# The last layer's setup rescheduled: routing, gathers and half the gate projection moved around a serial block inverse

## The diff under test

The order and the placing of work of the last layer change, on all four engines:

- PE projects keys before queries. Both parts of `keep_clock` before the row loop and the one behind the chunks go. Only the key gather stays ahead of the row loop. The gathers of q and v, the query products, the products `crow` and the turned keys come beside it, the first half of the gate projection stands in the block turn between rows 15 and 16, and the transposes of `perm` stand behind the block turn. The second half of the gate projection stands behind the chunks. The second half of the value projection stands between decay rows.
- DVE ranks the raw logits rather than their softmax; `perm` is built from the two positions of each token (two operations for each half of the tokens, four before). The per-expert masking of values comes after the permutation and is 20 columns wide, not 68.
- POOL takes over the softplus series and the inverse roots (a power of -0.5 rather than ACT's square root and DVE's reciprocal), and the low part of the values; `POOLED`, the heads whose `AT` POOL makes, goes from 6 to 4, and DVE makes the others.
- At the end each half of the tokens is normalised and gated by itself, and the second half's turn stands in the middle of the first half's output projection.

The core of the diff:

```diff
-        POOLED = 6
+        POOLED = 4
...
+            x_a, s_a, s2, pl, sp_ = (dl[:, i, :, :] for i in (0, 4, 5, 6, 7))
+            eab = dl[:, 2, 0, :].rearrange("p (o e) -> p o e", o=1).to_broadcast([P, NC, HEADS])
+            def series(k):
+                link(g.tensor_scalar(pl, pl, 1.0 / k, None, ALU.add))
+                link(g.tensor_tensor(pl, pl, s2, ALU.mult))
+            def inverse_root(ss, n):
+                g.wait_ge(S["squares"], n)
+                g.tensor_tensor(ss[:, :], ss[:, :], mhalf[:, :], ALU.pow).then_inc(S["roots"], 1)
+            g.wait_ge(S["aabs"], 2)
+            link(g.tensor_tensor(s2, s_a, s_a, ALU.mult))
+            link(g.tensor_scalar(pl, s2, 1.0 / 17, None, ALU.mult))
+            for k in (15, 13, 11):
+                series(k)
+            inverse_root(hmx, 1)
+            for k in (9, 7, 5, 3):
+                series(k)
+            link(g.tensor_scalar(pl, pl, 1.0, None, ALU.add))
+            link(g.tensor_tensor(pl, pl, s_a, ALU.mult))
+            link(g.tensor_scalar(pl, pl, 2.0, None, ALU.mult))
+            link(g.tensor_scalar(sp_, x_a, 0.0, None, ALU.max))
+            link(g.tensor_tensor(sp_, sp_, pl, ALU.add))
+            g.wait_ge(S["decay_exp"], 2)
+            link(g.tensor_tensor(sp_, sp_, eab, ALU.mult))
+            g.tensor_scalar(vals[:, :, 8:16], sp_, -1.0, -200.0, ALU.mult, ALU.max).then_inc(S["vals"], 1)
+            inverse_root(hsum, 2)
...
             for h in range(POOLED):
                 g.wait_ge(S["scan"], h + 1)
                 g.wait_ge(S["kkb"], h + 1)
                 g.tensor_tensor(at_head(h), MT[:, h, :].rearrange("p (c t) -> p c t", c=PC),
                                 kkb[h % 2].rearrange("p (c t) -> p c t", c=PC), ALU.mult).then_inc(S["at_pool"], 1)
+            g.wait_ge(S["hi"], 3)
+            g.tensor_tensor(split[:, 3, :], T_c[:, :], split[:, 2, :].bitcast(F32), ALU.subtract).then_inc(S["lo_v"], 1)
+            g.wait_ge(S["adj1_tile"], ET)
+            g.memset(Xf[0:B, :, B:2 * B], 0.0).then_inc(S["zeroed"], 1)
+            g.wait_ge(S["lo"], 2)
+            g.memset(T_a[:, :], 0.0).then_inc(S["zeroed"], 1)
...
+            for c in range(NC):
+                g.wait_ge(S["squares"], 3 + c)
+                g.tensor_tensor(hsum[:, c * HEADS:(c + 1) * HEADS], hsum[:, c * HEADS:(c + 1) * HEADS],
+                                mhalf[:, 0:HEADS], ALU.pow).then_inc(S["roots"], 1)
...
                     last.then_inc(S["sm_ps"], 1)
-                proj_chunk(fm(F_a), U_DQ, bank[4 - c], "dq_ps", c)
+                proj_chunk(fm(F_a), U_DK, bank[4 - c], "dk_ps", c)
...
-            proj_tm(fm(F_a), U_DV, bank[7], bank[0], "dv_ps")
+            proj_tm(fm(F_a), U_DQ, bank[5], bank[6], "dq_ps")
+            proj_chunk(fm(F_a), U_DV, bank[7], "dv_ps", 0)
...
             last.then_inc(S["vals_ps"], 1)
-            keep_clock(1, 16)
...
+            def value_half(ks):
+                for k in ks:
+                    last = mm(bank[0][:, :], fm(F_a)[:, k, P:2 * P], wslot(U_DV)[:, k, :], start=(k == 0),
+                              stop=(k == FC - 1))
+                return last
+            pe.wait_ge(S["hi"], 1)
+            pe.wait_ge(S["lo"], 1)
+            pe.wait_ge(S["silu"], 3)
+            gathered(0)
+            gathered(1)
+            gathered(2)
+            pe.wait_ge(S["a0"], 1)
+            for c in range(PC):
+                last = tp(bank[2][0:HEADS, c * P:(c + 1) * P], a4[:, c, :], ident[:, :])
+            last.then_inc(S["aT_ps"], 1)
+            pe.wait_ge(S["silu"], 5)
+            decay_row(0)
+            decay_row(1)
+            gathered(3)
+            decay_row(2)
+            pe.wait_ge(S["kp"], 2)
+            pair_products(0, 0, KK_BANKS, "kk_ps")
+            decay_row(3)
+            pe.wait_ge(S["kp"], 4)
+            pair_products(1, 0, KK_BANKS, "kk_ps")
+            decay_row(4)
+            pe.wait_ge(S["kkb"], 2)
+            pair_products(2, 0, KK_BANKS, "kk_ps")
+            decay_row(5)
+            pe.wait_ge(S["kkb"], 4)
+            pair_products(3, 0, KK_BANKS, "kk_ps")
+            decay_row(6)
+            value_half((0, 1))
+            decay_row(7)
+            value_half((2, 3)).then_inc(S["dv_ps"], 1)
             pe.wait_ge(S["at_pool"], POOLED)
             pe.wait_ge(S["at_dve"], HEADS - POOLED)
...
             last.then_inc(S["ab_ps"], 1)
-            pe.wait_ge(S["scan"], HEADS)
-            keys_tm(2)
-            keys_tm(3)
...
+            pe.wait_ge(S["hi"], 2)
+            pe.wait_ge(S["lo"], 2)
+            for n in range(FC, 2 * FC):
+                gathered(n)
+            def crow_product(j):
+                mm(bank[CROW_BANKS[j]][:, :], spread[0:HEADS, j, :], cT[:, :], start=True, stop=True)\
+                    .then_inc(S["crow_ps"], 1)
+            pe.wait_ge(S["cT"], 1)
+            pe.wait_ge(S["kp"], 6)
             pair_products(0, 1, QK_BANKS, "qk_ps")
-            pe.wait_ge(S["kd"], 3)
-            proj_chunk(fm(F_a), U_DG, bank[6], "dg_ps", 1)
+            pe.wait_ge(S["kp"], 8)
+            pair_products(1, 1, QK_BANKS, "qk_ps")
+            pe.wait_ge(S["qk"], 1)
+            pair_products(2, 1, QK_BANKS, "qk_ps")
+            pe.wait_ge(S["qk"], 3)
+            pair_products(3, 1, QK_BANKS, "qk_ps")
+            for j in range(PAIR_HEADS):
+                pe.wait_ge(S["qk"], 5)
+                if j >= 2:
+                    pe.wait_ge(S["crow"], j - 1)
+                crow_product(j)
+            pe.wait_ge(S["qk"], 7)
+            for c in range(PC):
+                if c >= 2:
+                    pe.wait_ge(S["kd"], c - 1)
+                keys_tm(c)
+            pe.wait_ge(S["hi"], 3)
+            pe.wait_ge(S["lo_v"], 1)
+            for p in range(PC):
+                pe.wait_ge(S["crow"], PAIR_HEADS if p else PAIR_HEADS - 1)
+                if p >= 2:
+                    pe.wait_ge(S["vp"], p - 1)
+                for c in range(NC):
+                    for part in range(2):
+                        last = mm(bank[VP_BANKS[p]][:, :], perm[:, c, p * P:(p + 1) * P],
+                                  tm2(split[:, 2 + part, :])[:, c, :],
+                                  start=(c == 0 and part == 0), stop=(c == NC - 1 and part == 1))
+                last.then_inc(S["vp_ps"], 1)
             pe.wait_ge(S["kd"], PC)
-            for j in range(1, PAIR_HEADS):
-                pe.wait_ge(S["qk"], 2 * j - 1)
-                pair_products(j, 1, QK_BANKS, "qk_ps")
-            pe.wait_ge(S["crow"], PAIR_HEADS)
             pe.wait_ge(S["qk"], HEADS)
             for t in range(B):
                 if t:
                               start=True, stop=True)
                 if t % 16 == 15:
                     last.then_inc(S["xd_ps"], 1)
-            pe.wait_ge(S["at_pool"], POOLED)
+                if t == 15:
+                    pe.wait_ge(S["vp"], PC)
+                    proj_chunk(fm(F_a), U_DG, bank[7], "dg_ps", 0)
+            for p in range(PC):
+                for c in range(NC):
+                    last = tp(bank[PT_BANKS[p // 2]][:, (p % 2) * N + c * P:(p % 2) * N + (c + 1) * P],
+                              permf[:, c, p * P:(p + 1) * P], ident[:, :])
+                if p % 2:
+                    last.then_inc(S["vp_ps"], 1)
             pe.wait_ge(S["xf"], 1)
             G = HC // 2
             for g_ in range(2):
                         last = mm(bank[g_][ro, n * B:(n + 1) * B], AT[re, g_ * G + n, ro], Xf[re, g_ * G + n, 0:B],
                                   start=True, stop=True)
                 last.then_inc(S["t32_ps"], 1)
-            pe.wait_ge(S["dg"], 2)
+            pe.wait_ge(S["vp"], PC + 2)
+            pe.wait_ge(S["dg"], 1)
             pe.wait_ge(S["xd"], 2 * NB)
             for g_ in range(2):
...
             pe.wait_ge(S["xf"], 2)
+            pe.wait_ge(S["zeroed"], 2)
...
             to_tokens(PC - 1)
-            keep_clock(5, 20)
-            for c in range(NC):
-                turn(tm(T_a), c, ("core", 0), 4, c)
-                proj_chunk(fm(F_a), U_DO, bank[4 + c], "fin_ps", c)
+            proj_chunk(fm(F_a), U_DG, bank[6], "dg_ps", 1)
+            pe.wait_ge(S["core"], 1)
+            for k in range(FC):
+                last = tp(bank[0][:, k * P:(k + 1) * P], tm(T_a)[:, 0, k * P:(k + 1) * P], ident[:, :])
+            last.then_inc(S["turned_ps"], 1)
+            pe.wait_ge(S["turned"], NC * 4 + 1)
+            for k in range(FC):
+                if k == FC // 2:
+                    pe.wait_ge(S["core"], 2)
+                    for m in range(FC):
+                        last = tp(bank[1][:, m * P:(m + 1) * P], tm(T_a)[:, 1, m * P:(m + 1) * P], ident[:, :])
+                    last.then_inc(S["turned_ps"], 1)
+                if k == 0:
+                    weight(U_DO)
+                last = mm(bank[4][:, :], fm(F_a)[:, k, 0:P], wslot(U_DO)[:, k, :], start=(k == 0), stop=(k == FC - 1))
+            last.then_inc(S["fin_ps"], 1)
```

(122 more changed lines are left out.)

254 lines of the change are left out of this document (82 added, 172 removed).

## The program it belongs to

```python
w_full = zeros.at[bi, li, sel].set(rw)             # top 2 of 4, weights normalised
q = _l2norm(_silu(h @ Wq)); k = _l2norm(_silu(h @ Wk)); v = _silu(h @ Wv)
beta = sigmoid(h @ Wb)
g = -exp(A_log) * softplus((h @ Wa) + dt_bias)
def step(S, x):                                    # per expert and head, over its tokens
    S = S * exp(gt)[..., None, None]
    delta = (vt[None] - einsum('bhk,ebhkv->ebhv', kt, S)) * bt[..., None]
    S = S + kt[None, :, :, :, None] * delta[..., None, :]
    ot = einsum('bhk,ebhkv->ebhv', qt * scale, S)
core = einsum('ble,eblhv->blhv', w_full, o)
gate = _silu(h @ Wg)
core = core * rsqrt(mean(core * core) + 1e-05) * o_norm_weight * gate
return core.reshape(Bs, Ls, VDIM) @ Wo
```

## The kernel as it stood

| | before |
|---|---|
| time, median of 3 (lowest to highest) | 354.23 us (353.57 to 354.88) |
| the profiled execution: time, span | 353.21 us, 351.5 us |
| busy share PE / DVE / ACT / POOL | 91% / 59% / 34% / 16% |
| input of the last layer turned (ACT `F_a`, L939) | 198.25 us |
| row loop, first and last instruction | 263.11 us to 286.58 us |
| DVE scans, L1491 | 8 of 1218 ns |
| POOL `zb` products, L354 | 8, 9.1 us in all |
| fp32 projection chunk (128 tokens), one of two | 3.7 us |
| ACT copy of a 128x512 bank | about 0.6 us |
| ACT zero blocks of `XT`, L1086 | 3, 4.0 us in all |
| DVE products `AT`, L1495; POOL's, L362 | 0.7 us; 1.27 us |
| gather of 128 features by `perm`, L684 | four (16 matmuls) in 3.9 us |
| POOL products with `q k^T` and the decay rows | 271.77 us to 294 us |

### One profiled run, no edit

One profiled execution on the slowest core, in us unless ns is written; L12 is line 12 of the kernel. 1 busy time (PEld: TensorE's weight loads), 2 busy tenths in 40 slices (PEclk: granted clock), 3 DMA queues, 4 the chain that ended last, 5 costly groups with the idle time before them and its releaser, 6 DMA issues.

```text
span 351.5 us, 5816 instructions
## 1 busy us (share of the span) xinstructions
PE 320.6 (91%) x2342; PEld 225.2 (64%) x2342; DVE 208.1 (59%) x543; ACT 117.8 (34%) x247; POOL 54.7 (16%) x75
## 2 busy tenths in 40 slices
PE   4499998899999999999999999998989759999995
PEld 3359596485858753577954544576675449989742
DVE  6646977387988774341403489942769994344251
ACT  5263265020201200132210254565476453531210
POOL 4600000100000000000000300074800794000000
PEclk9699999999999999999999989999987975899999
DMA  7997330204233111241000000000000000000001
GB/s 255 403 400 307 120 119 2 82 38 138 103 119 121 48 72 22 106 176 55 2 0 0 0 3 0 0 2 0 1 5 0 3 4 4 4 0 2 0 0 60
DMA packets 4156, 24.38 MB, mean 69 GB/s; under 512 B 857, under 2 KB 985, under 8 KB 1442
## 3 DMA queue, kind: packets, MB, share of 16 engines
q1 hardware_dynamic: 4130, 24.02, 18.3%
HBM read 23.50 MB, written 0.52 MB: 68 GB/s over the span
## 4 chain that ended last, share of the span: by engine, by line
PE 76%; DVE 16%; ACT 4%; issue 3%; DMA 1%; POOL 0%; SPq 0%; DVEq 0%; POOLq 0%; ACTq 0%
PE bank L422 16%; PE bank L506 8%; PE bank L436 6%; PE wide L422 5%; PE wide L436 4%; DVE bank L1508 3%; DVE T_n L1510 3%; PE bank L838 2%; PE wide L557 2%; PE bank L631 2%; PE bank L634 2%; PE bank L479 2%; PE bank L484 1%; PE wide L479 1%; ACT F_a L939 1%
## 5 line engine op out<-in xcount | busy, mean ns | idle before, releaser
L422 PE MATMUL bank<-ring,F_a 128*128 128x512 f32 x128 | 59.5, 614 | 0.7 <-ACT F_a L939 0.4
L422 PEld LDWEIGHTS bank<-ring,F_a 128*128 128x128 f32 x128 | 24.5, 198 | 28.3 <-issue 27.3
L506 PE MATMUL bank<-split 128*128 128x256 f32 x168 | 27.9, 314 | 9.8 <-ACT split L948 5.1
L506 PEld LDWEIGHTS bank<-split 128*128 128x128 f32 x168 | 23.5, 205 | 13.7 <-DVE split L1250 8.6
L307 POOL TENSOR_TENSOR rstd<-mv,mhalf 128x1 f32<-128x1 f32 x12 | 6.6, 549 | 132.5 <-DVE mv L1162 132.2
L939 ACT ACTIVATE F_a<-bank 128x512 f32<-128x512 f32 x8 | 4.8, 597 | 57.6 <-PE bank L400 57.6
L422 PE MATMUL wide<-ring,F_a 128*128 128x512 f32 x32 | 16.5, 663 | 1.4 <-ACT F_a L939 1.4
L948 ACT ACTIVATE split<-dst,ewl 128x256 fp32r<-128x256 bf16 x34 | 15.9, 501 | 1.0 <-DVE dst L1248 0.8
L506 PE MATMUL bank<-many 128*128 128x256 f32 x104 | 15.4, 296 | 0.0
L436 PE MATMUL bank<-F_b,ring 128*128 128x256 f32 x64 | 14.3, 382 | 0.0
L506 PEld LDWEIGHTS bank<-many 128*128 128x128 f32 x104 | 13.2, 191 | 1.7 <-issue 1.7
(11 more groups left out here) (357 smaller groups left out, 647.2 us busy)
## 6 DMA issues: line engine op xcount, KB each, us to landing
ring<-in_weights SPq DMA_DIRECT2D x20, 1024.0 KB, 4.9
rows<-in_rows SPq DMA_DIRECT2D x1, 1548.0 KB, 13.0
xs<-in_x SPq DMA_DIRECT2D x1, 512.0 KB, 3.7
out<-xs SPq DMA_DIRECT2D x2, 256.0 KB, 2.0
gw<-in_gw SPq DMA_DIRECT2D x1, 184.0 KB, 13.9
ws<-in_ws SPq DMA_DIRECT2D x1, 128.0 KB
edge_i<-in_edges SPq DMA_DIRECT2D x1, 34.0 KB, 1.7
ew<-in_edge_weights SPq DMA_DIRECT2D x1, 34.0 KB, 1.8
```

The lines of the kernel that those rows point to most:

```text
L422: last = mm(b[:, :], act[:, k, c * P:(c + 1) * P], wslot(u)[:, k, :], start=(k == 0), stop=(k == FC - 1))
L506: last = mm(bank[b][:, c * N:(c + 1) * N], held[:, 0, c * P:(c + 1) * P], held[:, 1 + part, :], start=False, stop=False, skip_group_check= ...
```

## A guess before measuring

PE was taken to bound the last layer up to the row loop (busy 60.7 of 64.1 us), then a DVE chain of 25.5 us. Terms: 21 - 4 + 2 = 19 us less, 354.2 to 335 us; range 329 to 342 us.

## Timing with the edit

New time over old: 0.968, so faster.

The changed kernel takes 342.4 us (median of 4 runs, 341.63 to 344.08); the kernel before took 353.99 us on the same chip. The ratio is 0.968, 95% interval 0.963 to 0.972: 11.6 us faster, 0.4 us outside the forecast range. The profiled execution took 342.76 us, its span is 341.0 us (353.21 and 351.5 us before). PE is busy for 309.6 us (91%), DVE 198.7, ACT 113.4 and POOL 71.0 us (21%, 16% before).

The account below looks back on a forecast made before the run.

Parts of the forecast that it names:

- The main cause of the gain: Last layer: PE work ahead of the row loop moves beside it, where PE and ACT have room; row loop 21 us earlier.
- The rival: Ahead of the row loop, kernel before: leaving out the unused matmuls is half of the gain, 348 us (0.983); no chance given.
- the first term: Ahead of the row loop: the remaining chain lets the loop start near 242 us, 21 us earlier.
- The second term: Beside the row loop: PE's and ACT's heavier load makes the joining wait about 4 us beyond DVE's 25.5 us chain.
- The third term: At the end: normalisation split by halves, with a shorter product between chunks, saves about 2 us.
- The shorter product between chunks: Between chunks, after the joining: a shorter product, counted with the split normalisation as saving about 2 us.
- The way to the other side: Beside the row loop: PE's clock falls further, ACT's queue runs over 15 us beyond it; about 357 us, slower 0.02.

## Looking back

### Why the prediction was wrong

The forecast was 335 us (329 to 342), 19 us less, from three terms: the row loop starts 21 us earlier; 4 us of that are lost because PE and ACT have more to do beside the loop than the loop lasts; 2 us come at the end. Measured, by the two traces: 14.5, 3.9 and 0, together 10.5 us of span and 11.6 us of time.

**The main cause of the gain** was named rightly: PE's work was moved from ahead of the row loop (the block inverse on DVE), where PE was busy for 60.7 of 64.1 us, to beside it, a chain of DVE instructions that needs PE for little. With only the four q gathers put back ahead of the loop the kernel took 347.0 us (ratio 0.983 for 0.968), 5 of the 11.6 us for about 5.5 us of gathers. The other moved pieces (v gathers, transposes of `perm`, decay-row products, turned keys) were not undone one by one; that they bring the rest is read from the trace. The rival, that leaving out the unused matmuls ahead of the loop brings it, falls: the kernel before without them took 354.8 us, ratio 1.002 (1.000 to 1.004). The forecast had counted both strings, 3.45 and 2.32 us, as removed from the path. That was wrong for the first: it covered a wait for DVE and kept the clock up, and without it PE idled 3.55 us and three gathers took 4.6 us for 3.0. The second did hold the path, by about 2.0 us, and the clock stayed at 1.00 without it. Without both, what the second gave back was used up behind the first, and the loop started at 263.4 us as before.

**The step that failed** is the first term, a row loop 21 us earlier, at about 242 us; it started at 248.64. The forecast said that DVE would no longer delay the gathers, which came true for the key gather. The chain it listed went from the projections straight to the key gather and put POOL's new series (the softplus) and powers (the inverse roots) at nothing; the series it named only as what might make the start slip. They are on the path: a power of 128x16 took 3.17 and 2.94 us, series steps of 0.25 us took up to 1.3 us while DVE worked, and the values came at 219.3 us. PE stood for 4.0 us and then worked for 8 us at the lower clock, where the products with `perm` and three gathers took 8.7 us, against 4.8 us with the wait filled. On top, DVE's low part of q took 2.92 us for 1.23 us beside POOL's low part of v.

**What the miss is made of** is less simple than these terms. Filling PE's wait with unused matmuls restored the clock and moved the loop by 0.3 us, the time not at all (342.84 us): POOL's `zb` and `AT` products, inputs of the loop, were next to finish, and PE waited 2.8 us and lost its clock there. Shortening the series from seven steps to one moved the loop by 2.6 us and the time not at all (343.6 us), and in its trace the clock stayed low until 302 us and not 292, into the solves. With the powers alone replaced by a constant (ratio 0.9655, 0.961 to 0.970) or POOL's low part alone made to wait for DVE's (0.9635, 0.959 to 0.968) the time was not told from the changed kernel's. Series and powers lightened together moved `zb` by 5.3 us and in the profiled run the joining not at all (ratio 0.961, 0.954 to 0.968). With all three, the series, the powers and the wait between the low parts, the end followed: 339.0 us, ratio 0.956 (0.952 to 0.960), 4.0 of the 7.4 us missed. So POOL's small work and its overlap with DVE together are shown as a cause of the shortfall, and about half of it is the best figure; the two intervals alone would allow from 1 to 7 us. How the 4.0 us divide among the three is not shown, as the kernels with one or two of them overlap this one or the changed kernel. In the traces of the others a lower clock took back what was gained in one place; why it fell longer in one than in another stays open, and so do the remaining 3 to 4 us.

**The second term held**: 4 us lost beside the loop forecast, 3.9 measured, by the cause forecast, that PE and ACT have more to do than the loop lasts. DVE's loop and last transpose were done at 274.1 us, PE reached the joining of the blocks at 278.15 us. Within it the block turn (PE turning the finished rows) came 22.5 us after the loop's start, where the forecast had 20, and what followed it was so much shorter.

**The third term failed as well**, 2 us forecast and none measured. From the last product back to token order to the end, 1.0 us is won. The 4.33 us of unused matmuls that went had covered a wait for DVE, which was ready at 338.4 us where they ended at 338.45; and the power of 128x8 (1.64 and 2.15 us on POOL) ends after DVE's other work in both halves, which waits 1.09 and 0.88 us for it. From the joining to the second solve 1.1 us is lost: 15.1 us for 14.0, as ACT's two copies of the turned `perm` (1.08 us) now stand ahead of the copies that the joining needs. The shorter product between chunks, counted on as part of the 2 us, brought 0.1 us (30.1 us for 30.2 from the second solve to the last product). This term was argued from the traces; no run tested it.

**The way to the other side**, a clock falling further and ACT's queue lengthening beyond the loop by 15 us, did not come: the granted clock beside the row loop is 0.81 for 0.83 and over the span 0.944 for 0.951, and the stretch from the loop to the joining lengthened by 3.9 us.

### What to carry to other kernels

When work moves to an engine that was idle, its operations there have to be measured before they are counted as free: here POOL's power of 16 columns costs as much as two and a half DVE scans of 512, and sits where PE waits for it. Removing one wait in a chain that goes round three engines shows only the next one; look for the engine whose queue is full from the first wait to the last, and relieve all of it. And a PE that is kept waiting can pay again afterwards (behind the wait of 4.0 us, 8.7 us for what takes 4.8), so the price of a wait is read with the matmuls behind it. Leaving out unused matmuls that only fill a wait gains nothing: two of the three strings here covered one.

### What the runs showed of the hardware

- POOL's power grows with its columns: 0.55 us for one column (12 of them), 1.64 and 2.15 us for 8, 2.9 to 3.2 us for 16.
- A two-input operation of DVE and one of POOL, all on SBUF, got in each other's way. POOL's ran from 243.98 to 246.36 us; DVE's, issued at 244.51 us, ended at 247.43 us, 1.07 us after POOL's end, and takes 1.23 us alone. The other way round, a step of POOL's series that takes 0.25 us alone, issued at 215.44 us behind DVE's operation of 215.41 to 216.64 us, took 1.31 us. The Trainium skill, page "SBUF — State Buffer", section "Who interferes with whom", says that such a pair contends for one read interface, that the port is an exclusive lock, and that the order of issue decides which one is blocked. By that rule DVE's would have ended 1.2 us after POOL's, and the traces agree to about 0.2 us.
- The granted clock fell to its lower level in or behind a wait of PE of 4.0 us (changed kernel), and likewise behind one of 2.8 us (with the first wait filled), and stayed there under full load for up to 8 us; with the first wait filled by unused matmuls it stayed at 1.00 there, and behind a wait of 2.0 us (the shortened series) it stayed at 1.00 too. The Trainium skill, "TensorE: Matmul & The Clock Gate", section "HAM oscillation — how this bites in real kernels", describes a kernel whose waits between bursts of matmuls make every burst start at the lower clock; the traces here agree for the waits of 4.0 and 2.8 us.
- The changed kernels spread more from run to run than the one before (352.8 to 355.1 us but for one run of 847.7 us), and the spread goes with the clock: with POOL's low part of the values made to wait for DVE's low part of the queries and nothing else altered, two runs at a mean granted clock of 0.963 took 338.2 and 338.4 us, one at 0.945 took 341.1, and two at 0.940 took 342.5 and 343.1 us.
